# Three statistics sets instead of four, and the third slot of bands loaded behind the last row blocks

### What does this kernel compute?

```python
def mix(x):                              # x: (32, 128, 32, 32) f32, already group-normalised
    x3 = dwconv(x, w3, b3, 1); x5 = dwconv(x, w5, b5, 2); x7 = dwconv(x, w7, b7, 3)
    x_out = einsum('bchw,oc->bohw', concat([x3, x5, x7], 1), w_pw) + b_pw[None, :, None, None]
    g = mean(x_out, (2, 3))
    h = mish(g @ w_a1.T + b_a1)
    weights = softmax(h @ w_a2.T + b_a2, axis=1)          # three weights per image
    return einsum('bk,bkchw->bchw', weights, stack([x3, x5, x7], 1))

out = x + mix(group_norm(x, groups=32, eps=1e-5))          # 4 channels in a group
```

### What was edited?

The statistics sets become three: row block 0, blocks 1 and 2, blocks 3 to 7. The loads of row blocks 6 and 7 are issued ahead of the third slot of bands. Block 3 has an aggregation of its own. The last bias of the gate becomes a 33rd row of the weights, against a row of ones in `hid`, so that the logits are one product instead of two. The slab statistics are spread later (pair 12 instead of pair 8), and VectorE normalises the slabs in another order between the gate's steps, with the four multiplications in one run behind the gate. ScalarE takes over one placement and one bias addition, and orders those after the gate otherwise. GpSimd's additions start later.

```diff
 ...
-SETS = (slice(0, 1), slice(1, 2), slice(2, 4), slice(4, 8))
+SETS = (slice(0, 1), slice(1, 3), slice(3, 8))
 ACT_ROWS = (4,)
 ...
     "pack_t": (("tap_sel", TAP_ROWS, FW), ("w_taps", TAP_ROWS, C)),
-    "pack_g": (("wpw", C, NK * C), ("chan_sum", P, 3 * RC), ("wa1", C, NH), ("wa2", NH, NK), ("b_pw", C, 1),
-               ("b_chan", C, NK), ("b_a1", NH, 1), ("b_a2", 1, NK), ("b_own", P, NK * OC)),
+    "pack_g": (("wpw", C, NK * C), ("chan_sum", P, 3 * RC), ("wa1", C, NH), ("wa2", NH + 1, NK), ("b_pw", C, 1),
+               ("b_chan", C, NK), ("b_a1", NH, 1), ("b_own", P, NK * OC)),
 }
 ...
         b_a1 = packed("b_a1")
-        b_a2 = packed("b_a2")
         ones = sb("ones_sb", [P, P])
 ...
         gate = sb("gate", [NH, 7, BC])
-        hid = sb("hid", [NH, STRIPS, BC])
+
+        hid = sb("hid", [NH + 1, STRIPS, BC])
         sm = sb("sm", [P, 8])
 ...
         scale_ready = per_set("scale_ready")
+        slab_stat = sem("slab_stat")
+        hid_one = sem("hid_one")
         normed = sem("normed")
 ...
             load_rows(5)
-            load_bands(2)
             load_rows(6)
             load_rows(7)
+            load_bands(2)
             sp.dma_start(packs["pack_g"][:, :], t["pack_g"][:, :]).then_inc(gate_in, 16)
 ...
             load_bands(7)
-            stores = ((pool_added, 1, 0), (mixed, 1, 4), (pool_added, 2, 1), (mixed, 2, 5), (pool_added, 3, 2), (pool_added, 4, 3))
+            stores = ((pool_added, 1, 0), (mixed, 1, 4), (pool_added, 2, 1), (mixed, 2, 5), (pool_added, 3, 2),
+                      (mixed, 3, 6), (mixed, 4, 7), (pool_added, 4, 3))
             for signal, n, u in stores:
 ...
                 store(sp, u)
-            for u in range(EVICTED_UNITS + 2, len(UNITS)):
+            for u in range(EVICTED_UNITS + 4, len(UNITS)):
                 sp.wait_ge(mixed, u - EVICTED_UNITS + 1)
 ...
             zero_bands(1, 1)
+            nc.scalar.copy(hid[NH:NH + 1, :, :], ones[NH:NH + 1, :].rearrange("p (k b) -> p k b", b=BC)).then_inc(hid_one, 1)
             place(0, 0)
 ...
             evict(10)
+            place(2, 3)
             place(2, 4)
 ...
             act.wait_ge(gate_dve, GATE_WEIGHTS)
-            weigh(0)
             evict(15)
             add_bias(4)
+            weigh(0)
             weigh(1)
+            add_bias(5)
+            add_bias(6)
             weigh(2)
-            add_bias(5)
             weigh(3)
 ...
-                for s, at in enumerate(SETS):
-                    if at.start >= NJ * q and at.stop <= NJ * (q + 1):
+                if q:
+                    pool.wait_ge(dve_stat[set_of(NR - 1)], 1)
+                else:
+                    for s in range(set_of(NJ - 1)):
                         pool.wait_ge(dve_stat[s], 1)
+                    pool.wait_ge(slab_stat, 1)
                 if q * NJ <= ACT_ROWS[0] < NJ * (q + 1):
 ...
             strip_tree(0, NJ)
-            scales(2)
             middle(0)
 ...
             middle(1)
-            scales(3)
+            scales(2)
             pool.wait_ge(slab_step, SLAB_STEPS)
 ...
             add_weighed(0, BRANCHES_ADDED[0])
+            pool.wait_ge(branch_added, BRANCHES_ADDED[3] + 1)
             add_weighed(1, BRANCHES_ADDED[1])
-            add_bias(6)
-            add_weighed(2, BRANCHES_ADDED[2])
             add_bias(7)
             add_bias(8)
+            add_weighed(2, BRANCHES_ADDED[2])
+            add_bias(9)
             add_weighed(3, BRANCHES_ADDED[3])
-            add_bias(9)
 ...
             def aggregate(s):
-                rs = [r for r in own_rows if SETS[s].start <= r < SETS[s].stop]
+                rs = [r for r in own_rows if SETS[s].start <= r < SETS[s].stop and r != TURNED]
                 dve.wait_ge(bn_done, own_rows.index(rs[-1]) + 1)
 ...
+
+            def aggregate_slabs():
+
+                dve.wait_ge(bn_done, own_rows.index(TURNED) + 1)
+                nc.vector.bn_aggr(stat[:, :, TURNED], bn6[:, TURNED, :, :].rearrange("p a b -> p (a b)")).then_inc(slab_stat, 1)
 ...
             row_stats(1)
+            row_stats(2)
             aggregate(1)
-            row_stats(2, (0,))
             negate_means(1)
             deviations(1)
-            row_stats(2, (1,))
             variances(1)
+            row_stats(3, (0,))
             normalise(1)
-            row_stats(3)
+            row_stats(3, (1,))
+            normalise(2)
+            aggregate_slabs()
+            place(1, 1)
+            row_stats(5)
+            place(1, 3)
+            row_stats(6)
+            row_stats(7)
             aggregate(2)
+            row_strips(1, DVE_STRIPPED)
             negate_means(2)
             deviations(2)
-            place(1, 1)
-            row_stats(5, (0,))
-            variances(2)
-            row_stats(5, (1,))
-            normalise(2)
-            place(1, 3)
-            lane_stats()
-            row_stats(6)
-            row_stats(7)
-            aggregate(3)
-            row_strips(1, DVE_STRIPPED)
-            negate_means(3)
-            deviations(3)
             column_strips(1, DVE_STRIPPED)
             product_sums(0)
-            variances(3)
+            variances(2)
             products(1)
 ...
                                     scaled_mask[:, :, :].unsqueeze(2).broadcast_to(shape), ALU.mult).then_inc(means_ready, 1)
-            place(2, 3)
-            slabs(0, 0)
+            lane_stats()
 ...
             assert n == GATE_MEANS
-            slabs(0, 1)
-            slabs(0, 2)
+            slabs(0, 0)
             dve.wait_ge(hid_copied, 2)
 ...
             follow(nc.vector.reciprocal(gate[:, 6, :], gate[:, 4, :]))
-            n = link(nc.vector.tensor_tensor(hid[:, :, :], gate[:, 5, :].unsqueeze(1).broadcast_to((NH, STRIPS, BC)),
+            n = link(nc.vector.tensor_tensor(hid[0:NH, :, :], gate[:, 5, :].unsqueeze(1).broadcast_to((NH, STRIPS, BC)),
                                              gate[:, 6, :].unsqueeze(1).broadcast_to((NH, STRIPS, BC)), ALU.mult))
             assert n == GATE_HIDDEN
-            slabs(0, 3)
-            slabs(1, 0)
+            slabs(0, 1)
+            slabs(0, 2)
             dve.wait_ge(gate_pe, 3)
 ...
             assert n == GATE_MAX
-            slabs(1, 1)
+            slabs(0, 3)
             dve.wait_ge(gate_act, 2)
 ...
-            slabs(1, 2)
-            slabs(1, 3)
+            for n in range(RC // SLAB_CHANS):
+                slabs(1, n)
             after = [mix_evicted(0), mix_evicted(1)]
 ...
                 pe.wait_ge(dve_stat[s], 1)
+                if s == set_of(TURNED):
+                    pe.wait_ge(slab_stat, 1)
                 if SETS[s].start <= ACT_ROWS[0] < SETS[s].stop:
 ...
                 pe.wait_ge(gate_dve, GATE_READ)
-                nc.tensor.matmul(out, ones[0:1, :], b_a2[:, :], start=True, stop=False)
+                pe.wait_ge(hid_one, 1)
                 pe.wait_ge(gate_dve, GATE_HIDDEN)
-                nc.tensor.matmul(out, hid[:, :, :].rearrange("p k b -> p (k b)"), wa2[:, :], start=False,
+                nc.tensor.matmul(out, hid[:, :, :].rearrange("p k b -> p (k b)"), wa2[:, :], start=True,
                                  stop=True).then_inc(gate_pe, 1)
 ...
                     reaches(0, (0, 1, 2, 3, 4))
-                if at == (3, 2):
+                if at == (3, 0):
+                    group_means(1)
+                if at == (3, 3):
+                    group_vars(1)
+                if at == (4, 0):
                     reaches(1, (5, 6, 7))
-                if at == (2, 1):
-                    group_means(1)
-                if at == (3, 0):
-                    group_vars(1)
-                if at == (4, 2):
+                if at == (5, 0):
                     turn(1, 0)
-                if at == (5, 0):
+                if at == (5, 2):
                     turn(1, 1)
-                if at == (5, 1):
-                    group_means(2)
-                if at == (5, 2):
+                if at == (6, 0):
                     turn(1, 2)
-                if at == (6, 0):
-                    group_vars(2)
-                if at == (6, 1):
+                if at == (6, 2):
                     turn(1, 3)
-                if at == (6, 3):
+                if at == (7, 0):
                     turn(1, 4)
-                if at == (8, 1):
-                    spread_stats()
                 if at == (9, 0):
 ...
                 if at == (10, 0):
-                    group_means(3)
+                    group_means(2)
                 if at == (10, 1):
 ...
                 if at == (10, 2):
-                    group_vars(3)
+                    group_vars(2)
                 if at == (10, 3):
 ...
                     gather_means()
+                if at == (12, 2):
+                    spread_stats()
                 if at == (12, 3):
 ...
     shared = {
-        "wa1": a("L0_conv_w_a1").T, "wa2": a("L0_conv_w_a2").T,
```

(3 more changed lines are left out.)

### Where does the old version spend its time?

How to read it: one execution, slowest core, us unless ns; L and a number is a source line. 1 busy time by engine, 2 the same in 40 slices (tenths; PEclk the granted TensorE clock), 3 DMA queues, 4 the chain that set the end, 5 groups by cost and what they waited for, 6 DMA issues and landing times.

```text
span 65.9 us, 1332 instructions; the slowest of 8 cores (65.2 to 65.9 us)
## 1 busy us (share of the span) xinstructions
PE 60.9 (92%) x404; PEld 58.7 (89%) x404; DVE 50.9 (77%) x129; ACT 40.4 (61%) x114; POOL 32.3 (49%) x70
## 2 busy tenths in 40 slices
PE   3999979999999999999999999999999999999900
PEld 3999969999999997999997989999999999999700
DVE  2985761497764779957977899999499999999960
ACT  5990384664559999865333234499999999910000
POOL 6793681394598189998610000050076896360000
PEclk9999999999999999999999999999999999999997
DMA  0878989999999999999999992085058940089121
GB/s 0 276 118 277 124 260 315 313 329 314 304 322 324 349 300 374 353 298 306 354 330 338 350 310 114 27 212 151 0 160 239 361 91 10 9 318 308 48 73 40
DMA packets 5254, 14.98 MB, mean 228 GB/s; under 512 B 928, under 2 KB 1792, under 8 KB 4864
## 3 DMA queue, kind: packets, MB, share of 16 engines
q1 hardware_dynamic: 5248, 14.91, 72.5%
HBM read 12.81 MB, written 2.10 MB: 226 GB/s over the span
## 4 chain that ended last, share of the span: by engine, by line
PE 52%; DVE 23%; issue 13%; ACT 8%; POOL 0%; ACTq 0%; DVEq 0%; POOLq 0%
PE ps L1239 27%; DVE x_own L1006 16%; PE ps L1118 9%; PE ps L1248 9%; ACT mix L524 4%; DVE xT L833 4%; ACT x_own L538 3%; PE ps L1101 3%; DVE bmix L997 1%; PE ps L1128 1%; PE ps L1052 1%; PE ps L1071 1%; ACT xT L379 1%; PE ps L1057 1%; ACT y_own L506 1%
## 5 line engine op out<-in xcount | busy, mean ns | idle before, releaser
L1239 PE MATMUL ps<-bands,xT 128*128 128x192 f32 x256 | 47.1, 331 | 0.5 <-ACT xT L379 0.5
L1239 PEld LDWEIGHTS ps<-bands,xT 128*128 128x128 f32 x256 | 41.0, 189 | 1.2 <-ACT xT L379 0.5
L1006 DVE SCALAR_TENSOR_TENSOR x_own<-ps,wt,x_own 128x128 f32<-128x128 f32 (+2 forms) x24 | 11.0, 481 | 1.5 <-ACT x_own L538 1.0
L524 ACT ACTIVATE mix<-y_own,bmix,wt 128x64 f32<-128x64 f32 x32 | 10.9, 425 | 1.3 <-DVE bmix L997 1.3
L752 DVE BATCH_NORM_STATS2 bn<-rows 128x6 f32<-128x512 f32 x12 | 7.7, 676 | 2.4 <-DMA rows<-x_rows_dram 2.4
L379 ACT COPY xT<-ps 128x512 f32<-128x512 f32 (+1 forms) x10 | 5.5, 554 | 6.3 <-PE ps L1118 6.1
L713 POOL TENSOR_TENSOR x_own<-x_own,mix 128x512 f32<-128x512 f32 x4 | 5.3, 1326 | 6.1 <-DVE x_own L1006 3.5
L1006 DVE SCALAR_TENSOR_TENSOR x_own<-y_own,wt,x_own 128x512 f32<-128x512 f32 x8 | 8.0, 1015 | 0.1
L1118 PE MATMUL ps<-ident,xn 128*128 128x128 f32 x54 | 7.9, 276 | 0.0
L1118 PEld LDWEIGHTS ps<-ident,xn 128*128 128x128 f32 x54 | 6.6, 144 | 0.3
L1248 PE MATMUL ps<-ones_sb 128*128 128x128 f32 x24 | 5.8, 434 | 1.1 <-POOL ones_sb L604 1.1
(11 more groups left out here) (98 smaller groups left out, 59.0 us busy)
## 6 DMA issues: line engine op xcount, KB each, us to landing
rows<-x_rows_dram SPq DMA_DIRECT2D x7, 512.0 KB, 9.1
bands<-bands_dram SPq DMA_DIRECT2D x16, 168.0 KB, 5.1
bands<-bands_dram SPq DMA_DIRECT2D x16, 132.0 KB, 5.3
x_own<-x_tiles_dram SPq DMA_DIRECT2D x2, 1024.0 KB, 11.4
out_dram<-x_own SPq DMA_DIRECT2D x6, 256.0 KB, 3.0
xT<-x_slabs_dram SPq DMA_DIRECT2D x1, 1152.0 KB, 13.0
rows<-x_rows_dram SPq DMA_DIRECT2D x2, 256.0 KB, 2.7
pack_g_sb<-pack_g_dram SPq DMA_DIRECT2D x1, 333.5 KB, 12.0
```

What stands on the lines that cost most here:

```text
L524: last = nc.scalar.activation(mix[:, c // 2, at:at + SPX], y_own[:, c // 2, at:at + SPX], ACT.Identity, bias=bmix[:, c:c + 1], scale=wt[:, ...
L1006: return nc.vector.scalar_tensor_tensor(own, branch(u, k), wt[:, k:k + 1], own, ALU.mult, ALU.add)
L1239: ins = nc.tensor.matmul(out[:, half, :, :, :], xT[:, c, 2 * BC * role:2 * BC * role + P], rhs, start=(role == 0), stop=(role == 1))
```

### How long did it take before?

| | before |
| --- | --- |
| time, median of 2 runs | 67.69 us (67.44 to 67.94) |
| the profiled execution: its own time | 67.57 us |
| span of its slowest core (6) | 65.9 us (cores 65.2 to 65.9) |
| TensorE busy / weight load | 60.9 us (92%) / 58.7 us (89%) |
| VectorE / ScalarE / GpSimd busy | 50.9 / 40.4 / 32.3 us |
| granted TensorE clock, mean of each core | 0.992 to 1.000 |
| DMA | 14.98 MB, mean 228 GB/s, 300 to 374 GB/s in most of 10 to 38 us |

### What happened to the run time?

Run time went up by 1.5%.

The changed kernel takes 68.8 us (median of 11 runs, 68.27 to 69.89), the kernel before 67.76 us (median of 10, on the same chips). The ratio is 1.0147, with a 95% interval of 1.0120 to 1.0174: slower by 1.5%, clear of noise, within the 2% bound and inside the stated range. In the profiled execution the slowest core's span is 67.1 us, against 65.9 before. Executions in which one core or one die ran well behind the others are left out of every ratio; of the old kernel with only the load order changed these were two of four, the profiled one among them, and there the other die is read.

What follows compares the result with a forecast made beforehand. TensorE was taken to bound the kernel: 67.69 us, minus 0.5 for products taken out, plus 0.9 for standing at the late third slot, gave 68.1 us, no change by the 2% bound. Range 67.0 to 68.9 us.

Steps and rivals of the forecast that it cites:

- TensorE bounds, and only what its queue loses or gains counts: Whole kernel: time is gained only where passes leave TensorE's queue, and lost where TensorE has to stand.
- everything else in the change: GpSimd's and VectorE's reordering shortens chains TensorE did not wait for; the slab statistics' product and transposes are only moved.
- the mixing only waits for TensorE: End of the kernel: VectorE's mixing only waits for TensorE's convolution passes.
- The late slot: Ninth pair: third slot lands at 25.5 to 26.6 us, TensorE is ready about 25.0 and stands some 0.9 us.
- The products taken out: One statistics set's two products, 0.12 us each, and the bias product ahead of the logits, 0.27 us; together about 0.5 us.
- its case for a slower kernel: Slot after 26.6 us and transposes waiting on row block 2's statistics: together 2 us, time 69.2 us; slower, chance 0.12.
- the two terms: The sum's parts: about 0.5 us saved by products taken out, 0.9 us lost standing for the third slot.
- the slot's term: Ninth pair: 0.9 us added for TensorE standing until the third slot of bands lands.
- the likeliest class: Whole kernel: time within 2% of the kernel before, chance 0.83.

### Why was the prediction right, and where it was off?

**The main cause.** The change made the kernel 1.04 us slower (68.8 against 67.76 us, ratio 1.0147, interval 1.0120 to 1.0174) because the third slot of bands, now loaded behind row blocks 6 and 7, lands after TensorE wants it for the ninth channel pair. In the changed kernel seven of eight cores stand 0.65 to 2.00 us ahead of that pair until this load ends, and the slowest core, 67.1 us, is the one that stands 2.00 us. (Core 6, 67.0 us, has another cause, told in the last section.) With the slot loaded ahead of row blocks 6 and 7 again and all else as changed, the ratio was 1.0014 (0.9991 to 1.0038). With only the order of loads changed in the kernel before, it was 1.0226 (1.0191 to 1.0262).

**TensorE bounds, and only what its queue loses or gains counts: right in the main.** From the ninth pair on the changed kernel's chain consists of TensorE's passes, 23.3 us of them in one row, and VectorE's last three steps. But the forecast put everything else in the change at nothing, and two small gains that it did not have showed in the time: in the mean of the cores the row of 142 passes took 23.34 us instead of 23.48, and what follows the last pass 3.22 us instead of 3.36. No run separates their cause. VectorE's work in the second half of the row did change:

```profile
49.37 5.12 DVE L1006 SCALAR_TENSOR_TENSOR x_own<-y_own,wt,x_own 128x512 f32<-128x512 f32 x4
54.42 9.29 DVE L1006 SCALAR_TENSOR_TENSOR x_own<-ps,wt,x_own 128x512 f32<-128x512 f32 x21
```

```profile
51.08 2.98 DVE L1012 SCALAR_TENSOR_TENSOR x_own<-y_own,wt,x_own 128x512 f32<-128x512 f32 x4
...
62.65 1.12 DVE L1012 SCALAR_TENSOR_TENSOR x_own<-ps,wt,x_own 128x128 f32<-128x128 f32 x3 [0.18 <-PE ps L1243]
```

Before (first two lines, core 6), VectorE's four additions of evicted branches took 5.12 us, with sums on GpSimd beside them, and from 54.42 us to its end it shows no wait; the other seven cores show the same. After (core 0) the four took 2.98 us, with GpSimd idle, and VectorE then stands for TensorE's passes, 1.03 us at 58.75 us and 0.18 us twice more. The forecast's reading that the mixing only waits for TensorE thus fits the changed kernel and not the one before, where VectorE had no slack in the last 9 us.

**The late slot, said to cost 0.9 us: right mechanism, sized too small.** The forecast let the slot land where row block 7 had landed before. It did: 26.4 against 26.3 us in the mean of the cores. But the forecast took this for 25.5 to 26.6 us, where the cores spread to 27.0 us, and charged 0.9 us, less even than the 1.05 us from its 25.0 us, when TensorE would be ready, to the middle of its own range. The ninth pair began at 26.7 us in the mean instead of 25.2, 1.5 us later, and at 27.15 instead of 25.27 us on the slowest cores. A middle of landings, read from one core, is the wrong price for a time that the latest core sets.

**The products taken out, said to be worth 0.5 us: the right size, in part by luck.** The products do cost what was said: 0.12 us for each of the set's two, and 0.22 us for the bias product (0.27 were said). The forecast booked all of them on the way to the end. In the changed kernel the stretch from the ninth pair to the end is 0.50 us shorter in the mean of the cores (39.92 against 40.42 us). Of this, 0.22 us is the bias product, and 0.28 us are the two gains above, which the forecast did not have. The set's 0.24 us lay ahead of the ninth pair, where TensorE only arrives earlier and waits longer for the slot.

With the slot's load put back the set's saving was not there either. The kernel was level with the one before (ratio 1.0014; 67.72 against 67.63 us), 0.55 us above what the products' 0.46 us promised. It reached the ninth pair 0.25 us later than the kernel before in the mean of the cores, though two products fewer lay ahead of it. The traces show what stood in their place: a set of row blocks 1 and 2 has to wait for block 2's statistics, 0.53 and 0.55 us on two cores, and with them comes the normalised block 1, late by 0.25 and 0.43 us on two others, and the last placement, 0.16 us on all. These waits fall on some cores and not on others, so that the longest core gains nothing (65.9 us in both profiled executions) where the mean one gains 0.2 us. Hanging the set's products two and more passes later, with the slot early, made it worse (ratio 1.0098), with the waits moved to the transposes. The forecast named such standing, but only in its case for a slower kernel, and gave it no term in the sum.

**The sum.** -0.5 + 0.9 gave 68.1 us; 68.8 us was measured, in the upper part of the range of 67.0 to 68.9 us. In the mean of the cores the two terms measured -0.50 and +1.54 us, and the sum missed by what the slot's term lacked. Slower by more than 2% did not come about, so the likeliest class was the right one; but a kernel slower by 1.5% was given as slower by 0.5%.

### What carries over to other kernels?

Before a load is moved behind others, find the moment at which its reader wants it and the moment at which the last of those others lands: if the engine that sets the end is its reader, every microsecond past that moment is lost, and up to it nothing is. Here the slot had 2.0 us to spare; a shift of 1.6 us (one block of 0.52 MB ahead of it) brought no wait for it, and one of 3.2 us (both blocks) a wait of up to 2.0 us. When sets are merged to save small products, the merged product waits for its latest member, and a product that is hung later to avoid this hands the wait on to what reads its result. Such a wait can fall on a few cores alone, and then the mean core gains and the slowest does not. Price both for the slowest core, not for the middle one.

### What did the runs show of the hardware that was not expected?

On core 6 of the changed kernel no load was waited for at the ninth pair, and yet its span is 67.0 us: it reached that pair at 27.08 us, when the slot had been in since 25.26 us. It was late from the start. TensorE of this core, and then of core 0:

```profile
6.66 1.20 PE L1252 MATMUL ps<-ones_sb 128*128 128x128 f32 x4
7.67 3.58 PE L1126 MATMUL ps<-ident,xn 128*128 128x128 f32 x18
11.08 0.28 PE L1065 MATMUL ps<-spread,group_mean 128*128 128x1 f32 x2
```

```profile
5.79 0.78 PE L1252 MATMUL ps<-ones_sb 128*128 128x128 f32 x4
6.79 2.16 PE L1126 MATMUL ps<-ident,xn 128*128 128x128 f32 x18 [0.22 <-DVE xn L809]
```

The same 18 passes took 3.58 us instead of 2.16, and the first convolution pass came at 11.81 us instead of 9.52. On this core VectorE had waited 1.05 us for the second half of the first row block and read it at 5.15 us. Core 0 of the kernel with the slot between the row blocks shows the same (4.99 us, and a first convolution pass at 11.72 us), and it was the slowest there, 66.9 us against 65.0 to 65.9 us of the others. The table by stretches gives core 6 of the changed kernel a granted clock (PEclk) of 1.00 in this window:

```profile
core 6: us, PE busy (x) PEld busy (x) DVE busy (x) ACT busy (x) POOL busy (x), PEclk, DMA share, GB/s
6.50:8.00 1.50, 1.50 (x8) 1.43 (x8) 1.10 (x4) 0.00 (x0) 0.02 (x1) 1.00 0.82 125
8.00:10.00 2.00, 2.00 (x11) 2.00 (x10) 0.84 (x3) 0.58 (x1) 1.93 (x3) 1.00 0.97 270
```

The single passes tell more. On both cores the first ones, up to 5 us, start 0.21 us apart, with the same granted clock of 1.00. On core 0 the distance falls to 0.11 us at 6.1 us, on core 6 only at 10.6 us. So the passes ran at half the pace for some 4.5 us more, which the clock column does not show. Of the 48 cores of the six profiled executions 46 change between 4.0 and 7.3 us, and only this core and core 0 of the kernel with the slot between the row blocks at 10.6 and 10.7 us. On both of these TensorE had stood 0.21 us for the first statistics, but cores on which it stood up to 0.5 us there changed in time, so what holds the pace down is left open. A core can lose 2 us in this way at the start, with no wait in TensorE's rows to account for it.
